# Matmuls that fill TensorE's waits, and another order on VectorE and ScalarE, at the start of a stencil, attention and expert kernel

**Profile.** One profiled execution on the slowest core, in us unless ns is written; L12 is line 12 of the kernel. 1 busy time (PEld: TensorE's weight loads), 2 busy tenths in 40 slices (PEclk: granted clock), 3 DMA queues, 4 the chain that ended last, 5 costly groups with the idle time before them and its releaser, 6 DMA issues.

```text
span 1217.3 us, 16080 instructions
## 1 busy us (share of the span) xinstructions
PE 1205.9 (99%) x5380; PEld 991.5 (81%) x5380; DVE 874.1 (72%) x1485; ACT 637.9 (52%) x1073; POOL 12.4 (1%) x35
## 2 busy tenths in 40 slices
PE   7999999999999999999999999999999999999998
PEld 4788888888888888888888888888888888888886
DVE  8877877876677668766875787578757875777555
ACT  5657654554455445544554455455545554555443
POOL 3000000000000000000000000000000000000000
PEclk9999999999999999999999999999999999999999
DMA  7311010101010001000100010001000100010000
GB/s 228 70 52 52 14 40 1 39 27 39 1 50 28 26 0 52 26 26 0 52 26 26 0 52 29 22 13 52 26 13 13 52 26 13 13 39 1 9 26 35
DMA packets 20702, 39.75 MB, mean 33 GB/s; under 512 B 7234, under 2 KB 8770, under 8 KB 20546
## 3 DMA queue, kind: packets, MB, share of 16 engines
q1 hardware_dynamic: 19248, 37.30, 10.1%
q0 software_dynamic: 544, 2.10, 0.9%
q10 hardware_dynamic: 882, 0.02, 0.0%
HBM read 37.31 MB, written 2.10 MB: 32 GB/s over the span
## 4 chain that ended last, share of the span: by engine, by line
PE 98%; DVE 2%; issue 0%; ACT 0%; POOL 0%; DVEq 0%; POOLq 0%; ACTq 0%
PE ps L1190 97%; PE ps L1263 0%; DVE poly L751 0%; DVE xT L1145 0%; PE ps L1219 0%; DVE fcw_lo L767 0%; DVE neg_inner L817 0%; DVE xT L778 0%; DVE x_dn L804 0%; DVE chunk_max L810 0%; DVE poly L722 0%; DVE blend L760 0%; DVE u_sum L1128 0%; ACT stage L589 0%; DVE h_lo L1092 0%
## 5 line engine op out<-in xcount | busy, mean ns | idle before, releaser
L1190 PE MATMUL ps<-xc_hi,w_hi 128*128 128x512 f32 x1008 | 392.5, 389 | 0.1
L1190 PE MATMUL ps<-xc_lo,w_hi 128*128 128x512 f32 x1008 | 392.4, 389 | 0.0
L1190 PE MATMUL ps<-xc_hi,w_lo 128*128 128x512 f32 x1008 | 392.4, 389 | 0.0
L626 ACT ACTIVATE silu<-ps 128x512 f32<-128x512 f32 x144 | 86.1, 598 | 326.9 <-PE ps L1190 326.9
L1190 PE MATMUL ps<-h_hi,w_hi 128*128 128x512 f32 x576 | 224.3, 389 | 0.0
L1190 PE MATMUL ps<-h_hi,w_lo 128*128 128x512 f32 x576 | 224.3, 389 | 0.0
L1190 PE MATMUL ps<-h_lo,w_hi 128*128 128x512 f32 x576 | 223.9, 389 | 0.0
L1190 PEld LDWEIGHTS ps<-xc_hi,w_hi 128*128 128x128 f32 x1008 | 189.3, 188 | 39.8 <-DVE u_sum L1128 0.5
L1190 PEld LDWEIGHTS ps<-xc_hi,w_lo 128*128 128x128 f32 x1008 | 189.3, 188 | 39.2
L1190 PEld LDWEIGHTS ps<-xc_lo,w_hi 128*128 128x128 f32 x1008 | 189.3, 188 | 39.1
L1109 DVE TENSOR_TENSOR h_lo<-hidden,h_hi 128x512 fp32r<-128x512 f32 x144 | 99.7, 692 | 144.9 <-ACT h_hi L640 144.9
(11 more groups left out here) (157 smaller groups left out, 988.3 us busy)
## 6 DMA issues: line engine op xcount, KB each, us to landing
piece<-in_moe_w SPq DMA_DIRECT2D x72, 384.0 KB, 3.0
out_x<-xT SPq DMA_DIRECT2D x8, 256.0 KB, 2.4
xT<-in_x_rows SPq DMA_DIRECT2D x2, 528.0 KB, 5.3
raw<-in_fc_w SPq DMA_DIRECT2D x1, 1024.0 KB, 6.0
x_up<-in_x_rows SPq DMA_DIRECT2D x1, 1024.0 KB, 11.1
x_up<-in_x_rows POOLq DMA_DIRECT2D x1, 1024.0 KB, 8.7
x_nb<-in_x_rows SPq DMA_DIRECT2D x1, 1022.0 KB, 13.1
x_nb<-in_x_rows POOLq DMA_DIRECT2D x1, 1022.0 KB, 11.1
```

The lines of the kernel that those rows point to most:

```text
L626: nc.scalar.activation(silu1[:, :], ps[:, BANK_E, :], ACT.Silu).then_inc(silu1_done, 1)
L1190: return nc.tensor.matmul(out_ap, lhsT, rhs, start=first, stop=last, skip_group_check=shared)
```

**Timings so far.**

- time, median of 3: 1218.73 us (1217.77 to 1219.14)
- profiled execution, its own time: 1219.13 us
- span of the profiled execution: 1217.3 us
- TensorE busy: 1205.9 us (99%)
- VectorE busy: 874.1 us (72%)
- ScalarE busy: 637.9 us (52%)
- chain that ended last: PE 98%, DVE 2%

**Reference program.**

```python
x = x + _L0_cond_ref(x, zX, zY, zR, 1, 1)      # stencil along tokens and along width, plus zR*y*(1-y)
x = x + _L1_cond_ref(x, W1, b1, v, types)      # pooling attention
x = x + _L2_cond_ref(x, expert_ids, ...)       # gelu FC 256 -> 1024, then 1024 -> 192 shared + 64 of one expert
x = x + _L3_cond_ref(x, gates, shared_gate, Wg, Wu, Wd, Sg, Su, Sd)   # 8 routed experts and a shared one

# _L1_cond_ref
attn_in = jnp.tanh(jnp.einsum('bsd,da->bsa', hidden, W1) + b1)
scores = jnp.einsum('bsa,a->bs', attn_in, v)
mask = where(type == 0, l <= j, where(type == 1, l >= j, l != j))
p = softmax(where(mask, scores[:, None, :], NEG_INF), axis=-1)
pooled = jnp.einsum('bjl,bld->bjd', p, hidden) / cnt[..., None]
```

**Change tried.** TensorE issues eight instead of seven warming matmuls before the first stencil products. It issues ten instead of two after the first chunk maxima, ahead of the outer sums, and two more behind the outer sums. VectorE makes the second masked scores and inner maxima ahead of the second chunk maxima and of the outer maxima, and splits the first two low halves of the FC weights behind the outer spread, and halves 2 to 4 behind the second pooled addition. ScalarE computes the second chunk exponentials ahead of the outer exponentials, and the factors ahead of the second copy of tokens.

```diff
-    WARM = 7
+    WARM = 8
+    FILL = [10, 2]
@@ ScalarE
             chunk_exponentials(0)
+            chunk_exponentials(1)
             outer_exps(0)
+            factor_exps()
             tokens_out(0, 1)
-            chunk_exponentials(1)
-            factor_exps()
@@ VectorE
             chunk_maxima(0, 0)
+            masked_scores(0, 1)
+            inner_maxima(0, 1)
             chunk_maxima(0, 1)
             outer_maxima(0)
             outer_exponents(0)
-            masked_scores(0, 1)
-            inner_maxima(0, 1)
             factors()
-            fc_low(0, 2)
             part_masks()
             outer_denominators(0)
             denominators(0)
...
             outer_spread(0, 0)
             outer_spread(0, 1)
-            fc_low(2, 3)
+            fc_low(0, 2)
             pooled_added(0)
             x2_low(0)
             pooled_added(1)
-            fc_low(3, 5)
+            fc_low(2, 5)
@@ TensorE
-            def keep_warm(n):
+            def keep_warm(n, bank=2):
                 for _ in range(n):
-                    mm(ps[:, 2, 0:P], ident[:, :], ident[:, :], True, True)
+                    mm(ps[:, bank, 0:P], ident[:, :], ident[:, :], True, True)
...
             pe.wait_ge(maxima_done, 1)
-            keep_warm(2)
+            keep_warm(FILL[0])
             outer_sums(0)
+            pe.wait_ge(chunks_asked, NTB)
+            keep_warm(FILL[1], SCORE_BANKS[1][0])
             outer_transposed(0)
```

**Forecast.** Bound: waits through VectorE's batch 0 softmax, then TensorE, for 40 us, then TensorE without a break. First FC product 2.6 us earlier, about 2.2 left at 39.66, less 0.3 for warming: net gain 1.9, 1216.8 us, range 1215.6 to 1218.6.

**Outcome.** The edit hardly moved the run time (-0.17%).

The changed kernel takes 1216.34 us (median of 22, 1215.80 to 1216.88) where the kernel before takes 1218.52 us (median of 22, 1217.58 to 1219.14): a ratio of 0.9983, 95% interval 0.9977 to 0.9989, or 2.18 us less. The profiled execution took 1216.51 us with a span of 1214.7 us.

The account below looks back on a forecast made before the run.

Parts of the forecast that it names:

- Everything from the opening reaches the end: After the first 40 us TensorE is busy without a break, so whatever the opening saves or loses reaches the end unchanged.
- The pair of low halves leaves the way to the weights, the outer exponentials come 1.4 us later, and the weights arrive 0.9 us earlier: Batch 0's softmax on VectorE: pair (1.29 us) moved, outer exponentials 1.4 us later, sums read near 24.2, weights 0.9 us earlier.
- The fills close most of the wait and hold the clock, which gives 0.9 us on the transposes and 0.9 on the pooled products: TensorE's 3.07 us wait mostly filled, clock expected to stay up: transposes give 0.9 us, pooled products about 0.9 more.
- the 2.6 given: Batch 0 on TensorE: the first FC product could start 2.6 us earlier, from earlier weights, transposes and pooled products together.
- VectorE arrives last and part is given back, leaving 2.2 us at the first FC down product: Low halves now precede the first pooled additions and hidden split; VectorE arrives last, about 2.2 us left at 39.66.
- The eighth warming matmul costs 0.3 us: Ahead of the stencil products, a stage that sets the pace: costs up to 0.48 us, taken as 0.3.
- the predicted gain of 1.9 us: Whole kernel: net gain forecast after the part given back and the eighth warming matmul's cost.
- The way to a slower time, 1221.4 us: Clock falls later, over dense products, costing over 1 us more, plus warming and VectorE stalls; slower had chance 0.06.

**Why the prediction was right, and where a step missed.**

**The main cause.** The kernel gained 2.18 us (1218.52 to 1216.34), most of it because TensorE's clock stays at 2.4 GHz (granted clock 1.00) over batch 0's transposes and pooled products, where it was at 1.2 GHz (0.50) before. It stays up because the new softmax order and the filling matmuls together leave TensorE no long wait ahead of batch 0's weights. Eight traces show it, cut at the arrival of these weights at TensorE. The first column of times runs from VectorE's first read of stencil products to the weights, the second from the weights to the first FC down product:

| kernel | to the weights, us | from there, us | granted clock 0.50 in the opening, about |
|---|---|---|---|
| before | 16.33 | 12.75 | 25.3 to 32.1 |
| before, eighth warming matmul added | 16.34 | 11.87 | 25.9 to 29.3 |
| before, fills added | 16.34 | 12.33 | 27.9 to 31.3 |
| changed, softmax order put back | 16.25 | 12.15 | 26.4 to 29.8 |
| changed, low halves put back | 16.21 | 11.04 | not low |
| changed, fills taken away | 15.45 | 11.42 | 22.9 to 26.3 |
| changed, seven warming matmuls | 15.30 | 11.52 | not low |
| changed | 15.32 | 11.52 | not low |

With the low halves of the FC weights put back alone, the weights come as late as in the kernel before and the work behind them stands in the old order, yet that work takes 11.04 us instead of 12.75 or 11.87: this 0.83 to 1.71 us is what the low clock cost. That kernel took 1216.59 us, 1.89 us less than the 1218.48 of the kernel before in the runs beside it. With the whole change the weights come 1.01 us earlier, and 0.48 us of that goes back behind them (11.52 instead of 11.04).

At the medians, putting back the old order of the second masked scores, chunk exponentials and factors alone cost 1.15 us (1217.49): the granted clock was at 0.50 from 26.46 to 29.5 us, and the weights came 0.93 us later than with the whole change, 0.22 of it lost ahead of every changed line. Taking the fills away alone cost 0.41 us (1216.75). Putting the low halves back alone cost 0.25 us (1216.59). With seven warming matmuls instead of eight it took 1216.12 us, 0.22 less and inside the spread. The fills alone, in the old order, gave 0.57 us (1217.75 against the 1218.32 of the runs beside them) with an interval that takes in no change at all. The kernel before itself took 1218.32 to 1218.52 us in three sets of runs, so differences of 0.2 us between sets say nothing.

**Everything from the opening reaches the end: right.** From the first FC down product on, the spans of both kernels need 1177.6 and 1177.7 us.

**The pair of low halves leaves the way to the weights, the outer exponentials come 1.4 us later, and the weights arrive 0.9 us earlier: right.** Counted from VectorE's first read of stencil products, the wide outer exponentials start 1.32 us later (22.73 - 10.12 against 21.87 - 10.58), the outer sums are read after 13.50 us (23.62 - 10.12) instead of 14.53 (25.11 - 10.58), and the weights reach TensorE 1.01 us earlier.

**The fills close most of the wait and hold the clock, which gives 0.9 us on the transposes and 0.9 on the pooled products: half right.** The clock stays up, the transposes fall from 1.97 to 1.26 us and the first eight pooled products from 2.07 to 1.16. With the earlier weights these terms add up to 2.7 us, not the 2.6 given; the first FC product came 2.52 us earlier (22.12 instead of 24.64 us behind the first stencil read). But the prediction credited the fills, and the larger part belongs to the order. The old order ends TensorE's outer sums early and leaves it idle behind them, fills or not: idle for 2.07 us with the fills alone, 1.77 us with only the softmax order put back, and the clock fell in both traces. With the low halves put back the outer weights were as late as in the kernel before, but the outer sums and the fills ran up to 0.79 us before them, and the clock stayed at 1.00. Without the fills the clock fell early in the profiled execution, at about 22.9 us, over outer sums that had slack, and it lost almost nothing. It was the fastest of eleven, though: in five others the granted clock averaged 0.997 over the span instead of 0.999, and they took 1216.80 to 1218.30 us. With the fills none of the 22 executions of the changed kernel averaged below 0.999 or took longer than 1216.88 us. So the fills count, but in some executions more than in others; where the clock was low in those five no trace shows.

**VectorE arrives last and part is given back, leaving 2.2 us at the first FC down product: right in size, with luck.** The distance from the first stencil read to the first down product fell from 29.08 to 26.84 us, by 2.24. VectorE is what arrives last, up to 33.9 us, with the moved pair of low halves on the chain of waits at 28.90 us. The 29.08 is a costly execution, though (1219.13 us, where the kernel before ran from 1217.58 to 1219.14): the old order, with one more warming matmul, showed 28.21 in its trace, since its clock was low for about half as long. Against that trace only 1.37 us is left. The price of the low clock is no fixed term, and a count from one trace came this near to the median partly by chance.

**The eighth warming matmul costs 0.3 us: this step failed.** It costs nothing that can be measured: 1218.07 against 1218.32 us when it was added alone, 1216.12 against 1216.34 us when it was taken away. The sum took the pace of the stencil products as given and added the delay of their start. In fact that pace changes from trace to trace. Their sixteen entries took between 7.04 and 8.48 us in eight traces, with seven or eight warming matmuls, and 0.3 us of start disappears in that. In the changed kernel entries start at 6.41, 7.27, 7.70 and 8.13 us: the pitch halves from 0.86 to 0.43 us on the way, as a step from 1.2 to 2.4 GHz would make it. The Trainium skill's page "TensorE: Matmul & The Clock Gate", Part 1, states that the number of slow matmuls at the start of a kernel varies from run to run; the eight traces, one of each kernel, agree with the 7.04 to 8.48 us above and VectorE's first read between 9.61 and 10.58 us. Without the 0.3 us the predicted gain of 1.9 us would have been 2.2, beside the 2.18 measured.

**The way to a slower time, 1221.4 us, did not come about.** The prediction gave it no full sum. It needed the clock to fall later, over dense products; with the whole change in place the trace shows a granted clock of 1.00 as long as TensorE works. Even where the clock did fall over the pooled products, with the fills alone, no execution took longer than 1218.32 us.

What is not settled: how the 2.18 us of the medians divides between the clock and the earlier weights to a tenth of a microsecond. The parts taken away one by one do not add up to it, and the kernels in whose traces the clock falls scatter over 1.6 to 2.3 us from fastest to slowest, those in which it holds over 1.0 to 1.2.

**What to carry to other kernels.**

When TensorE waits ahead of a stretch of dense work, look at where in the wait its own small work lies. Here the order that runs this work late, right up to the dense stretch, was worth 1.15 us and the filling matmuls 0.41; part of the 1.15 is that the order also brings the weights earlier. Put filling matmuls where the remaining gap is, and check the granted clock over the stretch behind it, not the gap alone. For effects of a few tenths of a microsecond, count from an event behind the last thing that varies by itself, and see where the profiled execution lies among the others: here one trace was among the slowest of its kernel and another the fastest.

**What the runs showed of the hardware.**

- Idle gaps of TensorE of 1.77 and 2.07 us behind the outer sums and fills, and of 2.37 us ahead of the outer sums where the fills were taken away, were followed by a granted clock of 0.50 (1.2 GHz); a gap of 0.79 us was not. The low clock also began while the next work was already running (from about 27.9 us with the fills alone, where work was resumed at 26.46), so it can come after the gap that it follows.
- The low stretch lasted from about 25.3 to 32.1 us in one execution of the old order and from about 25.9 to 29.3 us in another; the first took 0.87 us more up to the first FC down product (29.08 against 28.21). Where the low stretch lies counts too: one from 22.9 to 26.3 us, mostly over outer sums that had slack, cost almost nothing.
- The profile's granted clock reads 1.00 from the first microsecond on, also where the first stencil products run at twice their later pitch (0.86 against 0.43 us). At the start of a kernel the pitch of equal matmuls is the better witness.
